# Half groups of 512 queries for the row maxima of two attentions, split by GpSimd and sent part by part

## The chip, the cores and the metric

The kernel runs on one core of a Trainium2 chip. Its engines are named here as the profile names them: PE (TensorE, the matmuls), DVE (VectorE), ACT (ScalarE), POOL (GpSimd), and SP, whose queue issues the DMAs. Each works through its own list of instructions in order; semaphores tie them together. The metric is device time in microseconds (us) of one execution.

## What is computed

Four blocks in a row, each added to x behind a layer norm. Two of them hold the attentions that are changed; the mixture of experts and the state-space block between them are not touched.

```python
x = x + _layernorm(_L0_attn_ref(_layernorm(x), ...))   # causal attention, then a recurrence and an MLP
x = x + _layernorm(_L0_ffn_ref(_layernorm(x), ...))    # 8 experts
x = x + _layernorm(_L1_attn_ref(_layernorm(x), ...))   # selective scan
x = x + _layernorm(_L1_ffn_ref(_layernorm(x), ...))    # attention with key masks
...
scores = jnp.einsum('bhqd,bhkd->bhqk', q, k) / np.sqrt(HD)        # x is (4, 1024, 128), H = 16 heads, HD = 8
scores = jnp.where(causal[None, None], -jnp.inf, scores)
attn = jnp.einsum('bhqk,bhkd->bhqd', jax.nn.softmax(scores), v)
...
l = jnp.where(key_mask[:, None, None, :], logits, -jnp.inf)       # the last block: two masks, pos and ~pos
return jnp.einsum('bhqk,bkhd->bqhd', softmax(l), v)
```

## The kernel before

Both attentions come from one function, `attention(tag, causal)`, run by `run_attention`: the first with a causal mask, the second without one, but with 32 additional query columns for the 5 register tokens. The 4 x 16 heads are worked through as 16 groups (steps) of 4 heads. A group has 1024 queries and 1024 keys. Queries and keys lie in SBUF as bf16 pieces (50 rows a head), two heads beside each other.

For each group two passes are made over the scores.

- **Pass 1, the maxima** (`pe_max`, `dve_max`): PE computes scores with queries on the partitions, 128 queries by up to 512 keys for two heads (an item), into a ring of three PSUM banks `SA`; DVE takes each bank's row maximum (L556) into `m_cat`. `s1` lists the items: 24 in the causal attention (32 of the key halves less those that the mask empties, of 128 to 512 keys), 33 in the second (32 of 512 keys and one, "x", for the register queries, L423).
- **The rows** (`dve_rows`): when all items of a group are in, DVE joins the two key halves (L562), PE turns the 128-by-32 tile round (L412), DVE negates it (L565) and splits it into three bf16 parts by four instructions in a chain (L569 to L576). SP sends the parts by six DMAs (L382) into three additional rows of the queries' tile, so that pass 2 subtracts the maximum inside the matmul.
- **Pass 2** (`pe_scores`, `act_step`, `pe_values`): 16 key blocks of 128 keys in the second attention (8 for each query half, and one block for "x"), 12 in the causal one (4 and 8). Of each, PE computes the scores (L466), ACT the exponentials (L528), PE the products with the values (L497). Before the first of a group PE waits for `m_rows`, once a group.

**The order.** `pe_step` runs over the key blocks: values of block n, some items of pass 1, scores of block n+2, some items. `plan` has two slots a key block and says which items stand in each. While pass 2 works at group g, pass 1 is ahead: items 10 and up of group g+1, an empty place, the rows of g+1, another empty place, and items 0 to 9 of group g+2 (`LEAD = 10`). Ahead of the first step all items of group 0, its rows, and 10 of group 1 are done without pass 2 beside them. At the end there is nothing left to be ahead with: from the rows of the last group on, in step 14, only pass 2 runs.

SP's queue holds in each step, in this order: the stores of the step's first outputs (L391), the rows of g+1 (L382), the loads of keys and queries for g+3 (L372, L373; they wait for the last values of the step, as three buffers are turned over), the store of the last output. In the first attention the weights of the next blocks are loaded by 20 DMAs (L611) behind the rows of group 0. POOL only copies a group's values into place (L658), when the step that frees the buffer has ended.

## Time and profile before

| | us |
|---|---|
| median of 3 runs | 2801.23 (2800.74 to 2801.63) |
| the profiled execution, device time | 2801.85 |
| its span | 2800.1 |
| first attention, first maximum to last copy of an output | 123.9 to 640.5 |
| second attention, the same | 1962.9 to 2724.4 |
| DVE busy, PE busy, ACT busy, POOL busy (whole span) | 2019.7, 2122.3, 1532.7, 439.8 |
| granted clock of PE, mean | 0.902 of 2.4 GHz |

A profile is one execution. Busy time of PE is modelled from its pipelined instructions and can't be read as use of its peak. In a timeline, a row merges instructions of one line that stand together; what is in brackets is the idle time of the engine just before, and who ended it. "x64" counts instructions. In the first column stands the start, in the second the time from the first start to the last end.

### The profile page before, as it was taken

What the parts mean: (1) busy time and instruction counts of PE and PEld (TensorE: products, weight loads), DVE (VectorE), ACT (ScalarE), POOL (GpSimd) and SP (SyncE); (2) the same over time, 40 slices, a digit from 0 to 9 for tenths busy, and PEclk for the clock granted to TensorE, in tenths of its full rate; (3) what the DMA queues carried; (4) which work ended last, traced back from release to release, by engine and by line L of the source; (5) the groups of instructions that cost most, each with busy time, mean ns of one, the idle gap of its engine ahead of it and who ended that gap; (6) DMA issues with size and microseconds to landing.
All of it is one profiled execution on the core that took longest, in us unless ns stands there. A gap on an engine that the chain in (4) does not pass through costs nothing. (4 is left out here: it accounts for less than half of the span.)

```text
span 2800.1 us, 37219 instructions
## 1 busy us (share of the span) xinstructions
PE 2122.3 (76%) x13727; PEld 783.9 (28%) x13727; DVE 2019.7 (72%) x3286; ACT 1532.7 (55%) x2156; POOL 439.8 (16%) x353
## 2 busy tenths in 40 slices
PE   5478888887988483666666666664799999999984
PEld 2233333332433383222222122121122222222212
DVE  3478888863564252795895895994899999999933
ACT  4336666664455262553544554553077777777784
POOL 0100000000000345262261361361000000000000
PEclk8679999998999686898898898897599999999996
DMA  4531111113000021001001001002001010111003
GB/s 126 141 117 45 42 57 45 42 37 101 1 0 0 25 63 48 1 0 45 0 0 45 0 0 45 0 0 62 28 25 38 26 38 27 37 32 36 26 18 92
DMA packets 101101, 105.76 MB, mean 38 GB/s; under 512 B 28408, under 2 KB 72792, under 8 KB 100576
## 3 DMA queue, kind: packets, MB, share of 16 engines
q1 hardware_dynamic: 98880, 99.27, 12.1%
q0 software_dynamic: 2048, 4.20, 0.5%
q8 instruction: 107, 1.75, 0.3%
q14 instruction: 66, 0.54, 0.1%
HBM read 49.25 MB, written 52.56 MB: 36 GB/s over the span
## 5 line engine op out<-in xcount | busy, mean ns | idle before, releaser
L556 DVE TENSOR_REDUCE m_cat<-ps 128x1 f32<-128x512 f32 (+3 forms) x1824 | 1037.1, 628 | 118.6 <-PE ps L435 49.9
L528 ACT ACTIVATE work<-ps 128x1024 f32<-128x1024 f32 (+3 forms) x896 | 786.5, 932 | 438.4 <-PE ps L466 262.8
L435 PE MATMUL ps<-work 50*128 50x512 bf16 (+3 forms) x1792 | 538.5, 380 | 165.6 <-DVE m_cat L556 80.9
L497 PE MATMUL ps<-work 128*32 128x512 f32 (+3 forms) x3584 | 441.4, 565 | 0.9 <-ACT work L528 0.5
L1648 POOL TENSOR_TENSOR work<-work 128x1024 f32<-128x1024 f32 x128 | 301.2, 2353 | 427.4 <-DVE work L1601 412.7
L435 PEld LDWEIGHTS ps<-work 50*128 50x128 bf16 x1792 | 138.8, 93 | 694.9 <-DVE m_cat L556 575.3
L1601 DVE TENSOR_TENSOR_SCAN work<-ps,work 128x512 f32<-128x512 f32 x256 | 315.5, 1251 | 18.6 <-ACT ps L1503 4.3
L466 PE MATMUL ps<-work 53*128 53x512 bf16 (+3 forms) x1792 | 297.3, 360 | 15.7 <-ACT work L528 8.7
L1420 PE MATMUL ps<-work,w_ident 128*128 128x512 f32 x512 | 254.7, 620 | 71.3 <-POOL work L1648 71.0
L1503 ACT ACTIVATE ps<-work,a_neg 128x512 f32<-128x512 f32 x256 | 176.5, 693 | 94.6 <-DVE work L1601 85.4
L1413 PE MATMUL ps<-bc_parts,w_bc_sel 96*128 96x512 bf16 x256 | 82.6, 406 | 130.7 <-ACT work L1509 66.3
L658 POOL COPY work<-v_tok 128x256 f32<-128x256 f32 x32 | 12.6, 400 | 1070.6 <-PE ps L497 1070.6
L1590 DVE TENSOR_TENSOR work<-work,ps 128x1024 f32<-128x1024 f32 x128 | 149.1, 1206 | 5.1 <-PE ps L1413 5.1
L1420 PEld LDWEIGHTS ps<-work,w_ident 128*128 128x128 f32 x512 | 93.5, 193 | 200.2 <-POOL work L1648 127.9
L184 ACT ACTIVATE work<-ps 128x512 f32<-128x512 f32 x72 | 43.0, 597 | 190.8 <-PE ps L172 190.8
L1509 ACT COPY work<-ps 128x1024 f32<-128x1024 f32 x64 | 64.8, 1012 | 150.5 <-PE ps L1413 150.5
L201 DVE TENSOR_TENSOR work<-ps,work 128x512 f32<-128x512 f32 x64 | 44.3, 692 | 127.5 <-ACT work L195 127.5
L466 PEld LDWEIGHTS ps<-work 53*128 53x128 bf16 x1792 | 93.2, 95 | 126.3 <-ACT work L528 91.2
L172 PE MATMUL ps<-work,w_centre_w 128*128 128x512 f32 x128 | 81.2, 768 | 40.2 <-DVE work L820 13.6
L443 PE MATMUL ps<-w_mask_qk_h,w_ident_h 64*128 64x128 bf16 (+1 forms) x1024 | 97.8, 212 | 0.0
L497 PEld LDWEIGHTS ps<-work 128*32 128x32 f32 x3584 | 70.9, 108 | 84.5 <-issue 68.5
L1178 ACT ACTIVATE work<-ps,work 128x128 f32<-128x128 f32 x156 | 44.5, 368 | 69.7 <-PE ps L1139 69.7
(255 smaller groups left out, 2314.3 us busy)
## 6 DMA issues: line engine op xcount, KB each, us to landing
scratch_o<-work SPq DMA_DIRECT2D x64, 256.0 KB, 2.1
work<-scratch_k SPq DMA_DIRECT2D x128, 100.0 KB
work<-scratch_q SPq DMA_DIRECT2D x128, 100.0 KB
scratch_q<-work SPq DMA_DIRECT2D x96, 128.0 KB, 2.4
scratch_k<-work SPq DMA_DIRECT2D x96, 128.0 KB, 2.4
w_W<-in_W SPq DMA_DIRECT2D x2, 2048.0 KB
work<-scratch_o SPq DMA_DIRECT2D x16, 256.0 KB, 4.8
v_tok<-scratch_o SPq DMA_DIRECT2D x16, 256.0 KB, 5.4
```

The source lines that it names most:

```text
L435: mm = nc.tensor.matmul(dst[:, 0:width], q_cols(p, 2 * pr + par, qt * P, P)[rows, :], KP[p][rows, pr, half * CH:half * CH + width], start= ...
L443: mm = nc.tensor.matmul(dst[:, at:width], w["ident_h"][rows, part, :], w["mask_qk_h"][rows, part, 64 * part:P], start=False, stop=part == 1)
L466: mm = nc.tensor.matmul(SB[pr][:, par, off:CH], KP[p][rows, pr, kc * P:(kc + 1) * P], q_cols(p, 2 * pr + par, qh * CH + off, CH - off)[row ...
L497: mm = nc.tensor.matmul(OB[32 * j:32 * j + 32, off:CH], VP[p][:, kc, j, :], src, start=(kc == 0), stop=(kc == lastk[qh]))
L528: nc.scalar.activation(EB[slot_at[n]][pr][:, :, off:CH], SB[pr][:, :, off:CH], ACT.Exp, scale=SCALE).then_inc(sems["exp_done"], 1)
L556: nc.vector.tensor_reduce(dst, SA[(2 * i + par) % 3][:, 0:width], AX.X, ALU.max).then_inc(sems["scores1_read"], 1)
L1413: mm = nc.tensor.matmul(ps[:, bank0 + c, :], w["bc_sel"][:, k, :], bc_parts[:, c * CH:(c + 1) * CH], start=True, stop=True)
L1420: mm = nc.tensor.matmul(ps[:, 4 + 2 * i + c, :], w["ident"][:, :], HC[i][:, c * CH:(c + 1) * CH], start=(k == 0), stop=(k == DS - 1))
L1503: nc.scalar.activation(DA[h], DL[i][:, h * CH:(h + 1) * CH], ACT.Exp, scale=a_neg[:, i * DS + k:i * DS + k + 1]).then_inc(cs["da"], 1)
L1590: nc.vector.tensor_tensor(DBU[i], DU[i], b_rows, ALU.mult).then_inc(cs["dbu"], 1)
L1601: nc.vector.tensor_tensor_scan(hs[:, part], DA[h], DBU[i][:, part], hs[:, CH - 1:CH] if h else 0.0, ALU.mult, ALU.add).then_inc(cs["half"], 1)
L1648: nc.gpsimd.tensor_tensor(HC[i], HS[k % 2][i], CR[k % 2], ALU.mult).then_inc(cs["hc"], 1)
```

## The change

**Two units a group.** Pass 1 is cut into units of 512 queries: `s1` lists first all items of queries 0 to 511 (both pairs of heads), then those of 512 to 1023. In the causal attention unit 0 has 8 items and unit 1 has 16; in the second 17 (with "x" as the last) and 16. Each unit has its own joining, turn, negation, split and rows, and pass 2 waits for the rows of a query half only when it comes to that half. `m_cat`, `m_neg` and `m_parts` get a copy for each parity of units.

**The turn in the ring.** The turned tile takes a place of its own in the ring of three banks, behind the first item of the next unit: DVE joins the halves, reduces the next item's two banks, and negates the turned tile behind them; PE turns between that item and the following one.

**The split** goes from DVE to POOL (`pool_split`), and SP sends each part when it is there. On POOL the split of a group's unit 1 stands behind the copy of values, which waits for the end of the step before.

**The spread.** `plan` now spreads the items of a group evenly over the slots with no empty places (24 over 24, and 33 over 34), and `LEAD` counts from item 0 of group 0: 28 items are done ahead of the first step in either attention.

**Places.** The queries' tile is laid out half by half, so a query load writes two runs of 512 columns for each row, and not one of 1024. In SP's queue the rows of a group's unit 1 stand at the head of its step, those of the next group's unit 0 where the rows stood.

```diff
+            UNITS = 2
+            s1, NI = [], []
+            for unit in range(UNITS):
+                for pr in range(2):
+                    for qt in range(unit * QT // UNITS, (unit + 1) * QT // UNITS):
...
-            LEAD = 10
+            LEAD = NP1 + 4 if causal else NI[0] + 11
             plan = [[] for _ in range(2 * NQ)]
-            items = [(1, i) for i in range(LEAD, NP1)] + [None, (1, NP1), None] + [(2, i) for i in range(LEAD)]
-            for n, item in enumerate(items):
-                if item:
-                    plan[n * 2 * NQ // len(items)].append(item)
+            for n in range(NP1):
+                plan[n * 2 * NQ // NP1].append(divmod(LEAD + n, NP1))
+
+            RING = NU + UNITS
+            TURN = 2
...
-            def sp_rows(sp, gi, p):
-                sp.wait_ge(sems["m_split"], gi + 1)
+            def sp_rows(sp, gi, p, unit):
+                v = UNITS * gi + unit
                 for t in range(3):
+                    sp.wait_ge(sems["m_part"], 3 * v + t + 1)
                     for r in (HR + t, RT + HR + t):
...
             def sp_step(sp, gi, p, rows, load):
+                if UNITS == 2:
+                    sp_rows(sp, gi, p, 1)
                 for o in range(NO - 1):
                     sp_store(sp, gi, o)
                 if rows:
-                    sp_rows(sp, gi + 1, (p + 1) % NB)
+                    sp_rows(sp, gi + 1, (p + 1) % NB, 0)
...
+                unit, at = part_of(i)
+                if at == 1 and gi + unit > 0:
+                    pe_turn(pe, *before(gi, unit))
...
             def pe_scores(pe, gi, p, k, n):
-                if n == 0:
-                    pe.wait_ge(m_rows[p], k * MROWS)
                 qh, kc, off, diag = s2[n]
+                if kc == 0 and qh < UNITS:
+                    pe.wait_ge(m_rows[qh][p], k * MROWS)
...
+                if at == 0 and v > 0:
+                    dve_turned(dve, *before(gi, unit))
+                if at == NI[unit] - 1:
+                    dve.wait_ge(sems["scores1_read"], gi * NU + 2 * i + 2)
+                    nc.vector.tensor_tensor(m_col[:, 0:NM[unit]], m_cat[:, v % 2, 0, 0:NM[unit]],
+                                            m_cat[:, v % 2, 1, 0:NM[unit]], ALU.max).then_inc(sems["m_ready"], 1)
...
+            def pool_split(pool, gi, p, unit):
...
+                pool.wait_ge(sems["m_read"], v + 1)
+                nc.gpsimd.tensor_copy(parts[0], neg).then_inc(sems["m_part"], 1)
+                pool.wait_ge(sems["m_part"], 3 * v + 1)
+                nc.gpsimd.tensor_tensor(rest, neg, parts[0], ALU.subtract).then_inc(sems["m_chain"], 1)
...
-                    for g in range(NB, GROUPS):
-                        pool.wait_ge(sems["pv_done"], (g - NB + 1) * NQ)
-                        pool_v(pool, g, g % NB)
+                    for g in range(GROUPS):
+                        t["pool_split"](pool, g, g % NB, 0)
+                        if 0 < g <= GROUPS - NB:
+                            pool.wait_ge(sems["pv_done"], g * NQ)
+                            pool_v(pool, g + NB - 1, (g - 1) % NB)
+                        if t["UNITS"] == 2:
+                            t["pool_split"](pool, g, g % NB, 1)
```

**DVE, second attention, one group in the middle.** A row is one line's instructions in a stretch. Before:

```order
L556 TENSOR_REDUCE m_cat<-ps 128x1 x66
L562 TENSOR_TENSOR m_col<-m_cat 128x33
L565 TENSOR_SCALAR m_neg<-ps 40x128
L569 CAST m_parts<-m_neg 40x128
L571 TENSOR_TENSOR m_neg<-m_neg,m_parts 40x128
L574 CAST m_parts<-m_neg 40x128
L576 TENSOR_TENSOR m_parts<-m_neg,m_parts 40x128
```

With the change, the same reductions (L606, 66 in all), joinings (L612) and negations (L618):

```order
L606 TENSOR_REDUCE m_cat<-ps 128x1 x32
L612 TENSOR_TENSOR m_col<-m_cat 128x17
L606 TENSOR_REDUCE m_cat<-ps 128x1 x2
L618 TENSOR_SCALAR m_neg<-ps 40x128
L606 TENSOR_REDUCE m_cat<-ps 128x1 x30
L612 TENSOR_TENSOR m_col<-m_cat 128x16
L606 TENSOR_REDUCE m_cat<-ps 128x1 x2
L618 TENSOR_SCALAR m_neg<-ps 40x128
```

The chain of four has left DVE, and between each joining and its negation stand two reductions.

**PE, second attention, ahead of its first step.** Maxima (L435, "x" L423), turn (L412), scores of pass 2 (L466) before:

```order
L435 MATMUL ps<-work 128x512 x64
L423 MATMUL ps<-work 32x512 x8
L412 MATMUL ps<-w_ident,m_col 128x128
L435 MATMUL ps<-work 128x512 x20
L466 MATMUL ps<-work 128x512 x8
```

With the change (maxima L485, "x" L475, turn L454, scores L515):

```order
L485 MATMUL ps<-work 128x512 x32
L475 MATMUL ps<-work 32x512 x8
L485 MATMUL ps<-work 128x512 x2
L454 MATMUL ps<-w_ident,m_col 128x128
L485 MATMUL ps<-work 128x512 x20
L515 MATMUL ps<-work 128x512 x8
```

An item is two matmuls of maxima, so 28 items stand ahead of pass 2's scores where 43 stood.

**PE, second attention, step 15, after block 2's scores** (L515; values L546). With the change the last items of group 15 stand here:

```order
L546 MATMUL ps<-work 32x512 x4
L485 MATMUL ps<-work 128x512 x2
L515 MATMUL ps<-work 128x512 x4
L485 MATMUL ps<-work 128x512 x2
L546 MATMUL ps<-work 32x512 x4
L485 MATMUL ps<-work 128x512 x2
L515 MATMUL ps<-work 128x512 x4
L454 MATMUL ps<-w_ident,m_col 128x128
L546 MATMUL ps<-work 32x512 x4
L515 MATMUL ps<-work 128x512 x4
```

Before, no maxima stood in step 15 at all; the last ones were in step 14, about two thirds through.

## Rows read from the trace of the kernel before

**Rows 1.** Windows of one step each: PE, PEld, DVE, ACT, POOL busy; clock; DMA.
```profile
193.62:223.56 29.94, 26.48 (x325) 11.03 (x328) 25.23 (x54) 18.91 (x27) 0.40 (x1) 1.00 0.16 49
2152.18:2196.50 44.32, 40.89 (x363) 10.44 (x361) 42.34 (x72) 33.24 (x37) 0.40 (x1) 1.00 0.11 34
```

**Rows 2.** A window ahead of the second attention's first step, the same columns.
```profile
1980.00:1985.00 5.00, 4.24 (x8) 0.71 (x7) 4.69 (x8) 0.00 (x0) 0.00 (x0) 0.50 0.00 0
```

**Rows 3.** Timeline of DVE, start of the second attention: start, us, what.
```profile
1962.93 44.43 DVE L556 TENSOR_REDUCE m_cat<-ps 128x1 f32<-128x512 f32 x64 [8.12 <-PE ps L435]
...
2011.77 13.79 DVE L556 TENSOR_REDUCE m_cat<-ps 128x1 f32<-128x512 f32 x20
```

**Rows 4.** Timeline of DVE, one step of the second attention.
```profile
2152.18 39.71 DVE L556 TENSOR_REDUCE m_cat<-ps 128x1 f32<-128x512 f32 x64 [0.69 <-PE ps L435]
2192.39 1.29 DVE L556 TENSOR_REDUCE m_cat<-ps 128x1 f32<-128x512 f32 x2 [0.50 <-PE ps L423]
2193.71 0.19 DVE L562 TENSOR_TENSOR m_col<-m_cat 128x33 f32<-128x33 f32 x1
2194.39 0.28 DVE L565 TENSOR_SCALAR m_neg<-ps 40x128 f32<-40x128 f32 x1 [0.48 <-PE ps L412]
...
2195.53 0.28 DVE L576 TENSOR_TENSOR m_parts<-m_neg,m_parts 40x128 bf16<-40x128 f32 x1
2196.50 39.71 DVE L556 TENSOR_REDUCE m_cat<-ps 128x1 f32<-128x512 f32 x64 [0.68 <-PE ps L435]
```

**Rows 5.** Timeline of ACT, second attention: steps 0, 14, 14 to 15, the last copy.
```profile
2024.70 3.77 ACT L528 ACTIVATE work<-ps 128x1024 f32<-128x1024 f32 x4 [70.86 <-PE ps L466]
...
2647.46 1.94 ACT L528 ACTIVATE work<-ps 128x1024 f32<-128x1024 f32 x2 [0.56 <-PE ps L466]
...
2680.27 11.63 ACT L528 ACTIVATE work<-ps 128x1024 f32<-128x1024 f32 x12 [1.14 <-PE ps L466]
...
2723.77 0.58 ACT L541 COPY work<-ps 128x512 f32<-128x512 f32 x1 [1.19 <-PE ps L497]
```

**Rows 6.** Timeline of DVE, first attention, items 0 to 9 of group 1.
```profile
156.34 0.47 DVE L556 TENSOR_REDUCE m_cat<-ps 128x1 f32<-128x128 f32 x2
...
159.86 3.11 DVE L556 TENSOR_REDUCE m_cat<-ps 128x1 f32<-128x512 f32 x6 [0.39 <-PE ps L443]
...
167.38 1.02 DVE L556 TENSOR_REDUCE m_cat<-ps 128x1 f32<-128x384 f32 x2 [0.16 <-PE ps L443]
```

**Rows 7.** Timeline of ACT, first attention: steps 0, 14, 15, the last copy.
```profile
167.97 3.51 ACT L528 ACTIVATE work<-ps 128x1024 f32<-128x1024 f32 x4 [52.58 <-PE ps L473]
...
589.74 1.94 ACT L528 ACTIVATE work<-ps 128x1024 f32<-128x1024 f32 x2 [1.52 <-PE ps L473]
...
617.78 1.94 ACT L528 ACTIVATE work<-ps 128x1024 f32<-128x1024 f32 x2 [1.93 <-PE ps L473]
...
639.89 0.58 ACT L541 COPY work<-ps 128x512 f32<-128x512 f32 x1 [0.55 <-PE ps L497]
```

**Rows 8.** Timeline of DVE, first attention, the joining in a step.
```profile
220.81 0.19 DVE L562 TENSOR_TENSOR m_col<-m_cat 128x32 f32<-128x32 f32 x1
```

**Rows 9.** Timeline of SP's queue, first attention: rows, first load, store.
```profile
282.81 3.68 SPq L382 DMA_DIRECT2D work<-m_parts  x6
291.52 0.30 SPq L372 DMA_DIRECT2D work<-scratch_k  x1
...
294.49 8.70 SPq L391 DMA_DIRECT2D scratch_o<-work  x2
```

**Rows 10.** View of line L391, the store issued at 294.49.
```profile
DMA to landing us min/median/max: 4.2/4.2/4.2
```

**Rows 11.** Timeline of PE, first attention: the scores of block 4 begin.
```profile
299.78 0.38 PE L466 MATMUL ps<-work 53*128 53x512 bf16 x1
```

**Rows 12.** Groups of POOL's instructions: count, busy us, mean ns, idle before.
```profile
L1323 POOL COPY work<-work 128x132 f32 x39 | 11.6, 297 | 0.0
...
L1017 POOL TENSOR_SCALAR work<-w_w_x 128x128 f32<-128x128 f32 x1 | 0.5, 544 | 89.1 <-POOLq L95 89.1
```

More of the change, by code:

```diff
@@ L268, in build @@
         NB = 3
-        QW = GH * S + GH * XQ
+        QW = 2 * GH * (CH + XQ)
         RT = 64
@@ L283, in build, with q_cols, q_halves @@
         assert 2 * S * 7 >= NB * QW
-        def q_cols(p, j, at, n):
-            return QF[p][:, j * S + at:j * S + at + n]
         def x_cols(p, j):
-            return QF[p][:, GH * S + j * XQ:GH * S + (j + 1) * XQ]
+            return QF[p][:, GH * CH + j * XQ:GH * CH + (j + 1) * XQ]
         def attention(tag, causal):
             NX = 0 if causal else 1
-            s1 = []
-            for pr in range(2):
-                for qt in range(QT):
-                    for half in range(2):
-                        width = min(CH, P * (qt + 1) - CH * half) if causal else CH
-                        if width > 0:
-                            s1.append((pr, qt, half, width, causal and width == P * (qt + 1) - CH * half))
-            if NX:
-                s1.append(("x", None, None, CH, False))
+            Q_HALF = (0, GH * CH + NX * GH * XQ)
+            def q_cols(p, j, at, n):
+                at = Q_HALF[at // CH] + j * CH + at % CH
+                return QF[p][:, at:at + n]
+            def q_halves(p, j):
+                return QF[p][:, 0:2 * Q_HALF[1]].rearrange("p (h n) -> p h n", h=2)[:, :, j * CH:(j + 1) * CH]
+            UNITS = 2
[3 more added lines that the diff above has]
+                    for qt in range(unit * QT // UNITS, (unit + 1) * QT // UNITS):
+                        for half in range(2):
+                            width = min(CH, P * (qt + 1) - CH * half) if causal else CH
+                            if width > 0:
+                                s1.append((pr, qt, half, width, causal and width == P * (qt + 1) - CH * half))
+                if NX and unit == 0:
+                    s1.append(("x", None, None, CH, False))
+                NI.append(len(s1) - sum(NI))
             NP1 = len(s1)
@@ L328, in attention @@
             NEX = ex_at[-1] + 2
-            assert len(regular) % 2 == 0 and NU % 3 == 0
+            assert len(regular) % 2 == 0
             def after_scores(n, pr):
@@ L356, in attention @@
             s_xrows = [sem(f"{tag}_xrows{p}") for p in range(NB)]
-            m_rows = [sem(f"{tag}_m_rows{p}") for p in range(NB)]
+            m_rows = [[sem(f"{tag}_m_rows{unit}{p}") for p in range(NB)] for unit in range(UNITS)]
             o_stored = [sem(f"{tag}_o_stored{q}") for q in range(NO)]
@@ new lines, in pool_split @@
+            def pool_split(pool, gi, p, unit):
+                v = UNITS * gi + unit
+                neg, rest = (m_neg[:, v % 2, i, :] for i in range(2))
+                parts = [m_parts[:, v % 2, p, t, :] for t in range(3)]
+                pool.wait_ge(sems["m_read"], v + 1)
+                nc.gpsimd.tensor_copy(parts[0], neg).then_inc(sems["m_part"], 1)
+                pool.wait_ge(sems["m_part"], 3 * v + 1)
+                nc.gpsimd.tensor_tensor(rest, neg, parts[0], ALU.subtract).then_inc(sems["m_chain"], 1)
+                pool.wait_ge(sems["m_chain"], v + 1)
+                nc.gpsimd.tensor_copy(parts[1], rest).then_inc(sems["m_part"], 1)
+                pool.wait_ge(sems["m_part"], 3 * v + 2)
+                nc.gpsimd.tensor_tensor(parts[2], rest, parts[1], ALU.subtract).then_inc(sems["m_part"], 1)
@@ L580, in dve_step @@
+            def dve_step(dve, gi, ahead):
                 for n in range(NQ):
@@ L626, in _ @@
                 def _(pe):
-                    for i in range(NP1 + 1):
-                        t["pe_max"](pe, 0, 0, 1, i)
                     for i in range(LEAD):
-                        t["pe_max"](pe, 1, 1, 1, i)
+                        t["pe_max"](pe, i // NP1, i // NP1, 1, i % NP1)
                     for n in range(2):
@@ L645, in _ @@
                     nc.vector.memset(KP[0], 1.0).then_inc(s_init[0], 1)
-                    dve.sem_inc(sems["scores1_read"], 1)
-                    for i in range(NP1 + 1):
-                        t["dve_max"](dve, 0, 0, i)
                     for i in range(LEAD):
-                        t["dve_max"](dve, 1, 1, i)
+                        t["dve_max"](dve, i // NP1, i % NP1)
                     for g in range(GROUPS):
-                        t["dve_step"](dve, g, g % NB, ahead[g])
+                        t["dve_step"](dve, g, ahead[g])
                 def pool_v(pool, gi, p):
```

111 lines of the change are left out of this document (60 added, 51 removed).

## The prediction

> **What bounds the kernel now.** I read the windows first. One step of the second attention takes 44.32 us, and DVE is busy in 42.34 of them; in a step of the first it is busy in 25.23 of 29.94, PE in 26.48, ACT in 18.91 [rows 1]. So in the second attention DVE's list is the step. The timeline of DVE gives its parts: 64 reductions without a gap (39.71), 0.50 idle ahead of item "x", 1.29 for its two, and from 2193.68 to 2196.50 a passage of 2.82 for the rows, in which the joining takes 0.19, the wait for PE's turn 0.48, the negation 0.28, the chain of four 1.14 (2194.67 to 2195.81) and a wait for PE's next item 0.68 [rows 4]. In the first attention the passage lasts from 220.78 to the window's end at 223.56, 2.78 us [rows 1, 8]; the other idle time of DVE (29.94 - 25.23 less the passage's 1.3, so 3.4 us) is spread over waits for PE, and no engine alone is the step.
>
> Then the two ends. Ahead of the first step only pass 1 runs, at a granted clock of 0.50 (1.2 GHz) [rows 2]: 32 items take 44.43 us, 1.39 each [rows 3], where in a step one takes 39.71/32 = 1.24 [rows 4]. At the other end DVE has nothing to do from step 14's rows on, and ACT alone sets the pace: 12 exponentials in 11.63 us without a gap [rows 5]. Work taken out of the start and put behind step 14's rows costs little there, since DVE idles.
>
> **The change part by part.** The sum is made against the profiled execution, 2801.85 us, which is 0.6 above the median of the runs.
>
> Start of the second attention: 15 items fewer, 15 x 1.39 = 20.8, and the chain of four (1.1) is gone; one turn stays. First exponential 21.9 us earlier than 2024.70 [rows 3, 5]. What hides the new path to pass 2's first scores (turn, split, six DMAs of unit 0): ten items, 13.9 us. If that cover were gone, each us of lateness would cost one.
>
> Start of the first attention: the four items that now stand ahead of the step are the first four of group 1, done by 159.86 + 1.29 = 161.15; before, the tenth ended at 168.40 [rows 6]. That is 7.25 less, less the chain's 1.1, plus one more turn, between 0.5 and 1.7 (below): -7.0. The weights' DMAs are now issued some 20 us earlier, and group 0's rows of unit 1 stand behind them in SP's queue; these are wanted four blocks after the first exponential, so I put them at nothing.
>
> The price of a turn. The instructions that stay are a joining and a negation, 0.47, with gaps 0.5: the lower end, if all waits hide. The upper end is the old passage without its chain, 2.82 - 1.14 = 1.7. In the second attention two reductions of 1.24 together now stand between joining and negation, against an old wait of 0.48, so I am near the lower end, and add 0.3 because one bank of three is held by the turned tile and the next item must wait for it: 0.8. Then a step is 39.71 + 1.29 + 0.50 + 2 x 0.8 = 43.1; I take 43.2 (ends 42.5 and 44.9).
>
> Second attention: from the first exponential to step 14's are 622.76 us, 14 x 44.32 + 2.3 [rows 5]. Now 14 x 43.2 + 2.3: -15.7. Step 14 lasted 42.5 (2647.46 to 2689.96, the last two of the twelve being step 15's first) since DVE had stopped; now it is a full step: +0.7. Step 15 lasted 34.4 to 2724.35; its first 2.5 blocks now have two items each beside them, 2 x 1.24 us and not ACT's 1.94: +1.5. Its unit 1 rows have 4.5 blocks at 1.94, 8.7 us, for some 6 us of turn, split, issue and landing: no cost. Together -21.9 - 15.7 + 0.7 + 1.5 = -35.4.
>
> First attention: one turn follows a 512 wide item and is hidden as above (0.5), the other follows item 0, 128 wide, whose two reductions take 0.47 [rows 6], while PE has the scores of a block to do first: the old price, 1.7. A step is 29.94 - 2.78 + 2.2 = 29.4 (ends 28.2 and 30.6). From 167.97 to 589.74 are 14 steps and 2.6 [rows 7]: 14 x 0.54 = -7.5. Step 14, 28.04 before, +0.4; step 15, 22.7 to 640.47, +0.5 for unit 1's rows. Together -7.0 - 7.5 + 0.4 + 0.5 = -13.6.
>
> The even spread moves items from wide to narrow key blocks in the first attention; the old plan already had about one to a slot, and I give it nothing by itself.
>
> Split on POOL: no row shows these four instructions there. A copy of 132 columns took 297 ns, an operation of 128 columns 544 [rows 12]: at most 2 x 0.3 + 2 x 0.54 = 1.7 us a unit. POOL works 0.40 us in a step [rows 1]. In the first attention the split of unit 1 stands behind the copy of values, so 2.1 us after the last values; SP comes to these rows only after eight loads, 2.97 us, and a store of about another 0.3, like a load [rows 9]. Cost nothing; with that cover gone, up to 2 us a step.
>
> The Trainium skill speaks against this move: its page GPSIMD Engine Reference (section "Performance versus the Vector engine") has GpSimd about 1.96 times slower in a two-input elementwise operation and keeps "use DVE for elementwise" as the rule. By it, with the chain exposed at twice 1.14 us for 64 units and not 32, the sum would be 110 us worse. The rows do not bear that out for this place: DVE is the full engine and POOL the empty one.
>
> The sum: -35.4 - 13.6 = -49.0, so 2752.9 as profiled, 2752 against the median.
>
> **The rivals.** *Turns are not hidden.* PE works in order, and the turn may come late behind values or scores each time; then both turns cost 1.7. Steps of 44.9 and 30.6: -29 at the starts, +9 and +9 in the steps, +3 at the ends: -8, 2793. For it: in both old passages DVE waited for the turn. Against: in the old order nothing was put between.
>
> *Rows of unit 1 land late in the first attention.* PE's scores of block 4 now wait for them, with its later items and all of DVE queued behind. SP issues them after loads and store. From the last values (291.52, where the loads begin) to block 4's scores are 8.26 us [rows 9, 11]. Loads and store take 3.3, six issues 3.7 at most, and a store behind loads landed after 4.2 [rows 9, 10]: 11.2, late by 2.9. The item in front covers 1.3, so 1.6 a step, 15 times: +24, 2776. Against it: the loads' data have mostly passed when the last row is issued, and 16 partitions should be issued faster than 32.
>
> *The other side.* The same place, if the query loads, now in twice as many runs, take twice as long on the DMA engines. The store behind them then lands after 8.4 and not 4.2, the rows at 15.4, 5.8 beyond what is covered, in the 13 steps that load: +76, 2828. It decides from 49/13 = 3.8 us uncovered a step, rows landing 13.3 us after the last values. Against it: only the query half of the loads changes, and the bytes stay.
>
> *The change does not shorten the start*, because the first scores wait for rows all the same: rows of unit 0 would have to take 14 us; the old six took 3.7 to issue and at most 4.2 to land. By some us at most: 2757.
>
> **How the numbers follow.** Forecast 0.66; turns not hidden 0.14; late rows 0.12; the other side 0.05; the start held 0.03. The two ends of the turn's price in both attentions give 2726 and 2793. The range 2733 to 2787 leaves out most of the second case, the fourth and the lowest twentieth of the first. Faster by over 0.2% (5.6 us, about what a measurement of this kernel can tell from no change) is all but the other side and part of the unhidden turns: 0.91; within 0.2% 0.04; slower 0.05.
>
> **What would show it.** In the changed profile: first exponentials at about 161 and 2003 - 14 = 1989 (the second attention starts 14 earlier); steps of 43.2 and 29.4; DVE's negations with under 0.3 us of idle time before them in the second attention; last copy 34 to 36 us after step 15's first exponential; no wait of the scores for rows. It is wrong if PE waits for DMAs from m_parts, if the negations wait as long as before, or if the clock rises later after the first step begins than it did.

## The result, and the profile after

The changed kernel is slower: 2820.93 us (median of 4 runs, 2819.40 to 2822.64) against 2800.98 for the kernel before beside it, a ratio of 1.0075 with a 95% interval of 1.0058 to 1.0093. The prediction was 2752, and its range ended at 2787. The profiled execution has a span of 2820.8, 20.7 more than before. The two attentions went opposite ways, which the exponentials and copies of ACT's timeline show (what the page calls L579 and L592 are the exponentials L528 and the copies of before):

| us | before | after | difference | predicted |
|---|---|---|---|---|
| first exponential, first attention | 167.97 | 157.84 | -10.1 (2.3 of it earlier than the attention's start) | -7.0 |
| from there to its last copy's end | 472.50 | 527.43 | +54.9 | -6.6 |
| from there to the second attention's first exponential | 1384.23 | 1366.25 | -18.0 | -21.9 |
| from there to the second attention's last copy's end | 699.65 | 691.76 | -7.9 | -13.5 |
| the rest of the span | 75.75 | 77.52 | +1.8 | 0 |

The third row also holds the blocks between the attentions; the part of it that belongs to the second attention's start is 20.5 (below). So the second attention gave 28.4 of the 35.4 us that were forecast, and the whole loss lies in the steps of the first. Outside the attentions the changes (-2.3, +2.5 and +1.8) come to 2.0 in sum; no run explains them.

A step of the first attention took 29.94 [rows 1]; now it takes some 34. First one such step, from one copy of the first query half's output to the next; then the stretch in which pass 2 goes over from a step's first query half to its second, that is, around key block 4's scores and the turn of the next group's unit 0, by windows (start:end, length, busy time of each engine with its count of instructions, PE's granted clock as a share of 2.4 GHz, share and rate of the DMA engines):

```profile
202.47:236.32 33.85, 29.07 (x324) 11.25 (x322) 24.88 (x52) 19.01 (x27) 3.17 (x10) 0.85 0.13 42
...
298.00:302.00 4.00, 0.40 (x2) 0.09 (x1) 1.92 (x4) 0.00 (x0) 0.00 (x0) 0.73 0.29 97
302.00:305.00 3.00, 2.42 (x21) 0.83 (x23) 0.77 (x3) 1.70 (x2) 0.51 (x2) 0.50 0.01 1
305.00:308.00 3.00, 3.00 (x20) 0.89 (x20) 2.04 (x4) 2.65 (x4) 0.90 (x3) 0.50 0.26 95
308.00:311.00 3.00, 3.00 (x24) 0.87 (x20) 1.68 (x4) 1.20 (x2) 0.00 (x0) 0.65 0.03 5
311.00:314.00 3.00, 2.86 (x30) 0.65 (x22) 2.70 (x6) 2.62 (x3) 0.00 (x0) 1.00 0.01 1
```

Two things stand there. From 298 to 302 PE does next to nothing, and ACT and POOL nothing. And behind it, from 302 to about 310, PE runs at a granted clock of 0.50, 1.2 GHz, in a step in which the kernel before had 1.00 throughout [rows 1]. What PE waits for is in its timeline (start, time to the last end, work; in brackets the idle time before and its releaser):

```profile
302.58 1.03 PE L515 MATMUL ps<-work 53*128 53x512 bf16 x4 [4.19 <-DMA work<-m_parts]
303.55 0.47 PE L454 MATMUL ps<-w_ident,m_col 128*128 128x128 f32 x1
```

The scores of key block 4 (L515) wait 4.19 us for the DMAs from `m_parts`, the rows of unit 1; the turn of the next group's unit 0 (L454) is queued behind them, and DVE behind the turn:

```profile
289.89 0.17 DVE L612 TENSOR_TENSOR m_col<-m_cat 128x16 f32<-128x16 f32 x1
289.99 0.48 DVE L606 TENSOR_REDUCE m_cat<-ps 128x1 f32<-128x128 f32 x2
290.55 0.28 DVE L618 TENSOR_SCALAR m_neg<-ps 40x128 f32<-40x128 f32 x1
...
298.58 0.17 DVE L612 TENSOR_TENSOR m_col<-m_cat 128x16 f32<-128x16 f32 x1
298.68 1.28 DVE L606 TENSOR_REDUCE m_cat<-ps 128x1 f32<-128x512 f32 x2
304.06 0.28 DVE L618 TENSOR_SCALAR m_neg<-ps 40x128 f32<-40x128 f32 x1 [4.10 <-PE ps L454]
```

Unit 1's own turn is no trouble: its negation at 290.55 starts without a wait. POOL splits it by 293.32, and the four instructions take 1.64 us from the first start to the last end:

```profile
291.34 0.40 POOL L711 COPY work<-v_tok 128x256 f32<-128x256 f32 x1 [19.78 <-PE ps L546]
291.68 0.29 POOL L627 CAST m_parts<-m_neg 40x128 bf16<-40x128 f32 x1
...
292.90 0.42 POOL L633 TENSOR_TENSOR m_parts<-m_neg,m_parts 40x128 bf16<-40x128 f32 x1
```

SP, however, is then in the middle of the loads. A step later, in SP's queue (the time is that of issuing):

```profile
325.63 0.30 SPq L412 DMA_DIRECT2D work<-scratch_k  x1
325.98 0.82 SPq L414 DMA_DIRECT2D work<-scratch_q  x1
326.84 0.50 SPq L412 DMA_DIRECT2D work<-scratch_k  x1
327.39 0.78 SPq L414 DMA_DIRECT2D work<-scratch_q  x1
...
330.88 0.48 SPq L434 DMA_DIRECT2D scratch_o<-work  x1
331.41 3.73 SPq L425 DMA_DIRECT2D work<-m_parts  x6
```

The loads begin with the last values, at 325.63. Eight of them are issued by 330.84, in 5.2 us, where the eight of before took 2.97 [rows 9]: a load of queries now takes 0.75 to 0.82 to issue, and the three loads of keys that stand behind one, which are not changed, 0.50 and not 0.33. The rows are issued from 5.78 to 9.51 us after the last values. In the 11 such places between 210 and 600 us the scores start 10.7 to 12.3 us after them, in most 1.2 us after the sixth issue; they were due at 7.1 (291.31 to 298.39). The waits are 3.6 to 5.2 us, 3.9 in the mean, and one stands in every step that loads:

```profile
PE ps L515 <- DMA work<-m_parts: 42.7, 11, 5.2
DVE m_neg L618 <- PE ps L454: 41.7, 11, 5.2
```

(Engine, line waited for, total, number and longest wait, 210 to 600 us.)

In the second attention the timeline of DVE shows what a turn costs there:

```profile
2187.47 6.28 DVE L606 TENSOR_REDUCE m_cat<-ps 128x1 f32<-128x512 f32 x10 [0.53 <-PE ps L485]
2193.78 0.17 DVE L612 TENSOR_TENSOR m_col<-m_cat 128x16 f32<-128x16 f32 x1
2193.88 1.28 DVE L606 TENSOR_REDUCE m_cat<-ps 128x1 f32<-128x512 f32 x2
2195.07 0.27 DVE L618 TENSOR_SCALAR m_neg<-ps 40x128 f32<-40x128 f32 x1
2195.64 18.65 DVE L606 TENSOR_REDUCE m_cat<-ps 128x1 f32<-128x512 f32 x30 [0.29 <-PE ps L485]
```

From the end of one reduction, 2193.75, to the start of the next but two, 2195.64, are 1.89, of which 1.24 are the two reductions between: 0.65 a turn. Against the passage of 2.82 of before [rows 4] stand two of these, and one new wait of 0.53 a step. A step takes 43.57 ("x" exponentials at 2639.37 and 2682.94), where it was 44.32 [rows 1].

### The profile page after: what moved, and what is told of

Read it like the earlier page. It is cut to its first block and busy times, and to the rows that moved or that the text cites. A ratio compares the mean times of both kernels' runs of the same rounds, so it can differ in the third digit from the quotient of the medians.

```text
span 2820.8 us, 37729 instructions
## 1 busy us (share of the span) xinstructions
PE 2135.6 (76%) x13759; PEld 788.6 (28%) x13759; DVE 2002.3 (71%) x3222; ACT 1533.4 (54%) x2156; POOL 530.2 (19%) x609
## 3 DMA queue, kind: packets, MB, share of 16 engines
q0 software_dynamic: 2048, 4.20, 0.5%
q8 instruction: 107, 1.75, 0.3%
## 5 line engine op out<-in xcount | busy, mean ns | idle before, releaser
L606 DVE TENSOR_REDUCE m_cat<-ps 128x1 f32<-128x512 f32 (+3 forms) x1824 | 1046.0, 628 | 140.1 <-PE ps L485 87.7
L579 ACT ACTIVATE work<-ps 128x1024 f32<-128x1024 f32 (+3 forms) x896 | 785.0, 931 | 456.5 <-PE ps L515 310.0
L485 PE MATMUL ps<-work 50*128 50x512 bf16 (+3 forms) x1792 | 511.1, 384 | 129.2 <-DMA work<-scratch_q 54.2
L546 PE MATMUL ps<-work 128*32 128x512 f32 (+3 forms) x3584 | 454.1, 580 | 0.7 <-ACT work L579 0.5
L515 PE MATMUL ps<-work 53*128 53x512 bf16 (+3 forms) x1792 | 294.6, 378 | 64.2 <-DMA work<-m_parts 53.0
L485 PEld LDWEIGHTS ps<-work 50*128 50x128 bf16 x1792 | 134.6, 94 | 679.8 <-DVE m_cat L606 542.1
L1477 PE MATMUL ps<-work,w_ident 128*128 128x512 f32 x512 | 264.0, 643 | 68.7 <-POOL work L1705 68.7
L627 POOL CAST m_parts<-m_neg 40x128 bf16<-40x128 f32 x64 | 18.3, 286 | 757.6 <-DVE m_neg L618 757.6
L515 PEld LDWEIGHTS ps<-work 53*128 53x128 bf16 x1792 | 91.8, 97 | 139.9 <-DMA work<-m_parts 57.6
L172 PE MATMUL ps<-work,w_centre_w 128*128 128x512 f32 x128 | 77.4, 740 | 39.4 <-DVE work L877 13.5
L546 PEld LDWEIGHTS ps<-work 128*32 128x32 f32 x3584 | 72.3, 110 | 82.1 <-issue 56.9
```

The source lines that it names most:

```text
L485: mm = nc.tensor.matmul(dst2[par][:, 0:width], q_cols(p, 2 * pr + par, qt * P, P)[rows, :], KP[p][rows, pr, half * CH:half * CH + width], ...
L515: mm = nc.tensor.matmul(SB[pr][:, par, off:CH], KP[p][rows, pr, kc * P:(kc + 1) * P], q_cols(p, 2 * pr + par, qh * CH + off, CH - off)[row ...
L546: mm = nc.tensor.matmul(OB[32 * j:32 * j + 32, off:CH], VP[p][:, kc, j, :], src, start=(kc == 0), stop=(kc == lastk[qh]))
L579: nc.scalar.activation(EB[slot_at[n]][pr][:, :, off:CH], SB[pr][:, :, off:CH], ACT.Exp, scale=SCALE).then_inc(sems["exp_done"], 1)
L606: nc.vector.tensor_reduce(dst, SA[bank_at(gi, i, par) % 3][:, 0:width], AX.X, ALU.max).then_inc(sems["scores1_read"], 1)
L1477: mm = nc.tensor.matmul(ps[:, 4 + 2 * i + c, :], w["ident"][:, :], HC[i][:, c * CH:(c + 1) * CH], start=(k == 0), stop=(k == DS - 1))
```

## The experiments

The theory (Q): the first attention's loss is the wait for unit 1's rows, they are late because SP issues them behind eight loads and a store, and the wait costs twice, once itself and once by PE's clock (C). Rivals: the split on POOL (P), the loads' data in the DMA engines (R), two units being dearer by themselves (U). Each time stands beside runs of the kernel before on the same chip; those medians lie between 2796.5 and 2799.7. A ratio can differ a little from the quotient of the two medians, as it leaves out some of the runs. Lines of code are those of the changed kernel.

### Whose loss it is

```diff
-        run_attention("b", True, ...)          # first attention, changed
+        run_attention_before("b", True, ...)   # first attention, all functions of the kernel before
```

> The first attention is that of the kernel before (one unit a group, split on VectorE, old layout and old order), the second that of the changed kernel. From the traces: from the clearing of the keys' tile to the last copy of an output the second attention took 771.3 us before and 742.9 after. If the two attentions don't act on each other, 2801 - 28.4 = 2773; the whole loss of the changed kernel, 48 us over this, then lies in the first attention. If the second attention's gain hung on something of the first (where its end leaves the clock, or the queue), the time is nearer 2801.

Measured 2772.87, ratio 0.9908 (0.9892 to 0.9925). The sum of the two traces was 2773. No action of the attentions on each other shows; the second's part of the change is a gain of 26 us by the ratio (21 to 30), 28 by the traces, and the changed kernel lies 48 above this one, by its first attention.

### The split on POOL

```diff
                         t["pool_split"](pool, g, g % NB, 0)
+                        if causal:
+                            t["pool_split"](pool, g, g % NB, 1)
                         if 0 < g <= GROUPS - NB:
                             pool.wait_ge(sems["pv_done"], g * NQ)
                             pool_v(pool, g + NB - 1, (g - 1) % NB)
-                        if t["UNITS"] == 2:
+                        if not causal:
                             t["pool_split"](pool, g, g % NB, 1)
```

> First attention only: GpSimd splits unit 1 ahead of its copy of the values, so some 2 us earlier; SP's queue is unchanged. Theory Q: the parts wait for SP, not SP for the parts; no change, 2820 within 3. Rival P (the split on GpSimd, behind the copy, makes the rows late): the scores' wait of 4.2 us shrinks by 2 or goes, a step is 2 to 5 us shorter, 26 to 66 us in all: 2755 to 2795.

Measured 2821.28, ratio 1.0091 (1.0074 to 1.0108). The waits are as before (42.5 us in 11). The parts wait for SP, not SP for the parts: rival P falls.

### The rows ahead of the loads, and amid them

```diff
                 if rows:
                     sp_rows(sp, gi + 1, (p + 1) % NB, 0)
+                    if causal:
+                        sp_rows(sp, gi + 1, (p + 1) % NB, 1)
                 if load:
                     sp.wait_ge(sems["pv_done"], gi * NQ + NQ)
                     sp_load(sp, gi + NB, p)
```

(And the rows of unit 1 leave the head of the step there, those of group 0 go ahead of the first step; POOL's order is that of the run above.)

> First attention only: the rows of unit 1 of group g+1 are issued in step g right behind those of unit 0, so ahead of the eight loads and the last store, and GpSimd splits both units ahead of its copy of the values. Theory Q (SP's queue: the rows come late because their issue stands behind eight loads, 5.2 us, and a store, 0.5): block 4's scores wait for no rows, DVE's negation behind them waits under 0.5 us instead of 4.1, PE's granted clock stays at 1.00 through the step, a step takes 29.4 us instead of 34.45, 13 x 5.05 = 66 us less: about 2755. Rival U (two units are dearer by themselves: a second turn, joining and negation a step): the wait only moves to the turns, a step stays above 33: 2805 to 2821. Rival R (transfers of the loads delay whatever is in flight): the loads are issued some 4 us later and are wanted a step later, no cost; by it this run is as fast as by Q, and the run with the rows amid the loads tells them apart.

Measured 2763.92 (2754.86 to 2772.96), ratio 0.9861 (0.9845 to 0.9878). No wait of L515's scores for rows is left, nor one of DVE's negation, and 57 us are back, not 66. U falls. The rest is in the steps: eight of thirteen take 30.65, the others 29.0 to 30.2, and they differ by PE's clock. Two steps of this kernel; then three windows around block 4's scores where the slow one begins, and two around them where the quick one begins:

```profile
264.73:295.39 30.66, 28.82 (x324) 11.46 (x322) 24.81 (x52) 19.11 (x27) 3.13 (x10) 0.89 0.14 46
324.64:353.64 29.00, 26.62 (x324) 11.01 (x325) 24.74 (x53) 19.11 (x26) 3.44 (x11) 0.98 0.16 49
261.00:264.00 3.00, 2.34 (x21) 0.85 (x13) 2.73 (x6) 1.67 (x2) 0.17 (x1) 0.94 0.38 126
264.00:267.00 3.00, 3.00 (x26) 1.17 (x28) 2.20 (x6) 2.12 (x4) 1.24 (x4) 0.50 0.69 246
267.00:270.00 3.00, 3.00 (x17) 0.65 (x11) 1.35 (x4) 1.19 (x2) 0.00 (x0) 0.50 0.11 34
321.00:324.00 3.00, 2.34 (x23) 0.86 (x21) 2.86 (x7) 1.40 (x2) 0.00 (x0) 1.00 0.43 143
324.00:327.00 3.00, 2.66 (x33) 1.08 (x31) 2.47 (x7) 2.82 (x4) 1.41 (x4) 1.00 0.68 231
```

So here the clock falls without a long wait: PE's waits between 210 and 600 us are 85, of 0.4 us at most, for banks that DVE reads. The Trainium skill (TensorE: Matmul & The Clock Gate, "A second HAM failure mode: psum-queue depth-cycling") describes a kernel whose engine idles shortly and often for PSUM banks and whose clock goes up and down with it; the trace agrees in so far as 0.50 from 264 to 270 stands behind such waits. It doesn't bear them out as the cause: at 323.31 and 323.90 PE waits the same 0.21 and 0.37 as at 263.04 and 263.63, is as busy (2.34 of 3 us), and the clock stays at 1.00.

The second run issues the rows behind four of the eight loads (`sp_load` over heads 0 and 1, `sp_rows` of unit 1, `sp_load` over heads 2 and 3):

> First attention only: the rows of unit 1 are issued behind four of the eight loads, and the other four loads and the last store behind them; GpSimd splits unit 1 ahead of the values' copy. Theory Q: they are issued 2.6 + 0.5 = 3.1 us earlier, so the scores of block 4 wait 4.2 - 3.1 = 1.1 us, and PE's clock may or may not fall on so short a wait: a step of 30.5 to 33, 2768 to 2800. Rival R (what makes the rows late is the loads' data on the DMA engines, which are then half in flight in front of them and half right behind them): the rows need as long to land as before, the wait falls by under 1.5 us: 2800 or more.

Measured 2767.51, ratio 0.9901 (0.9884 to 0.9917). One passage in SP's queue and PE's timeline:

```profile
402.42 0.30 SPq L412 DMA_DIRECT2D work<-scratch_k  x1
...
404.16 0.78 SPq L414 DMA_DIRECT2D work<-scratch_q  x1
404.99 3.71 SPq L425 DMA_DIRECT2D work<-m_parts  x6
```

```profile
409.89 0.60 PE L520 MATMUL ps<-work 53*128 53x512 bf16 x4 [0.38 <-DMA work<-m_parts]
```

The rows are issued 2.57 after the last values and not 5.78, and the scores start at 7.47 and not 10.69: 3.2 us earlier by 3.2 us of the queue, though the data of four loads are just in flight. In both kernels the scores start 1.2 us after the sixth issue ends. The same 1.2 stands in nearly every one of the 13 places of both kernels. That is what Q says, and R has nothing left. The wait of 0.38 is one of the short ones: where an issue is held up it is 0.7 to 1.5. The early steps, mostly behind waits of about 1.1 us or more, take 30.2 to 31.6 us at a clock of 0.88 to 0.90, the later ones 28.2 to 29.5 mostly at 1.00.

### The price of the loads' issue

```diff
-                    src = scratch_q[gi * GH + j, :, :].rearrange("r (h n) -> r h n", h=2)
-                    sp.dma_start(q_halves(p, j)[r:r + HR, :, :], src).then_inc(loaded[p], 16)
+                    for h in range(2):     # first attention only
+                        sp.dma_start(q_cols(p, j, h * CH, CH)[r:r + HR, :],
+                                     scratch_q[gi * GH + j, :, h * CH:(h + 1) * CH]).then_inc(loaded[p], 16)
```

> The changed kernel with each query load of the first attention sent as two DMAs of one half (50 pieces of 1 KB each) instead of one DMA of 50 x 2 pieces: the same bytes and pieces, twelve issues a step instead of eight, the rows behind them as in the changed kernel. It measures the slope on the suspected wait. Theory Q (SP's issuing time): the wait of block 4's scores changes by just as much as the twelve issues take longer or shorter than the eight (5.2 us). At 0.33 us an issue (a load of 50 pieces in the kernel before) they take 4.0: the wait falls from 4.2 to 3.0 and the time by 13 x 1.2 = 16 us, to 2805; at 0.5 an issue they take 6.0: plus 10, 2831. Rival R (the data of the loads in the DMA engines): pieces and bytes are the same, the wait stays at 4.2 whatever SP shows, 2820 within 3.

Measured 2811.22, ratio 1.0036 (1.0024 to 1.0048), 10 us less than the changed kernel. Twelve issues can be faster than eight:

```profile
458.28 0.30 SPq L412 DMA_DIRECT2D work<-scratch_k  x1
458.62 0.70 SPq L417 DMA_DIRECT2D work<-scratch_q  x2
459.37 0.33 SPq L412 DMA_DIRECT2D work<-scratch_k  x1
...
462.76 0.34 SPq L438 DMA_DIRECT2D scratch_o<-work  x1
463.15 3.68 SPq L429 DMA_DIRECT2D work<-m_parts  x6
```

Here the rows begin 4.87 us after the last values, the scores at 9.78, and the wait is 2.69. In other steps an issue is held up and they begin as late as 6.49; over 11 places the mean is 5.45 against 5.86 in the changed kernel, and the mean wait 3.3 against 3.9. Size and sign follow Q; the gain is less than the undisturbed steps show.

### What the wait costs beside itself

The rows stay late, but PE is kept busy in front of its wait:

```diff
+                if causal and kc == 0 and qh == 1 and 1 <= gi <= GROUPS - NB:
+                    wait_count(pe, sems["exp_done"], gi, NEX, after_scores(n, 0))
+                    for i in range(16):        # 28 in the second run
+                        rows = slice(RT * (i % 2), RT * (i % 2) + HR)
+                        nc.tensor.matmul(SB[0][:, i % 2, 0:CH], KP[p][rows, 0, 0:P],
+                                         q_cols(p, i % 2, CH, CH)[rows, :], start=True, stop=True)
                 if kc == 0 and qh < UNITS:
                     pe.wait_ge(m_rows[qh][p], k * MROWS)
```

> The changed kernel, its queue and its late rows untouched. In steps 1 to 13 of the first attention PE does 16 matmuls of 512 columns (16 x 0.22 = 3.5 us at full clock) into the free scores bank ahead of its wait for unit 1's rows; block 4's scores overwrite them. Theory C (the wait costs twice: its own 3.6 to 4.2 us, and the clock, which falls to 0.50 behind it for some 6 us): PE isn't idle, the clock stays at 1.00, the rows come no earlier; a step takes 28.5 + 3.8 = 32.3 instead of 34.1, 13 x 1.8 = 23 us less: 2797. Rival S (the 1.9 us a step beyond the wait are not the clock's: the passage itself, the buffers' order): the time stays at 2821 or goes above.

Measured 2813.52, ratio 1.0046 (1.0030 to 1.0061). I had taken 0.22 us for a matmul; two ran at once, the 16 took 2.11 us, and 1.9 to 3.2 us of idle time remained. The wait wasn't filled, so the run doesn't decide between C and S. In 12 of its 13 places the granted clock of the next 10 us was under 1.00; in the thirteenth, behind a rest of 1.87, it held.

> As the run with 16 filling matmuls, with 28: there the 16 took only 2.1 us (two at once, 0.13 each), PE stood still for another 1.9 to 3.2 us, and the granted clock fell to 0.50 all the same, so that run did not make the condition it was to test. 28 take 3.7 us and reach to where the rows land. Theory C (the wait costs its own 3.6 to 4.2 us and then the clock): the clock stays at 1.00 behind the rows in most steps, the rows come no earlier, a step takes about 32.3 instead of 34.1 to 34.5: 2795 to 2800. Rival S (what a step loses beyond the wait isn't the clock's): steps stay at 34, 2820 or above. If the wait is as short but steps still exceed 32.5, the clock's rows say whether it fell.

Measured 2800.09, ratio 1.0005 (0.9995 to 1.0014): 21 us of the loss are gone, with the rows as late as ever. Where the rest of the wait was 0.59 to 1.13 (seven of thirteen places) the next 10 us ran at full clock; of the six rests of 1.36 to 1.75 they did behind one (1.39). Three of the rests are 0.59, 1.36 and 1.75; two of them in PE's timeline, and the three windows behind them:

```profile
299.36 0.60 PE L521 MATMUL ps<-work 53*128 53x512 bf16 x4 [0.59 <-DMA work<-m_parts]
...
365.11 0.39 PE L521 MATMUL ps<-work 53*128 53x512 bf16 x2 [1.75 <-DMA work<-m_parts]
```

```profile
299.36:309.36 10.00, 9.28 (x94) 3.12 (x94) 7.93 (x16) 8.19 (x10) 1.41 (x4) 1.00 0.09 30
331.60:341.60 10.00, 9.66 (x79) 2.89 (x79) 7.18 (x15) 8.12 (x9) 1.40 (x4) 0.83 0.09 30
365.10:375.10 10.00, 9.69 (x66) 2.95 (x66) 5.77 (x13) 6.59 (x8) 1.41 (x4) 0.66 0.08 30
```

In the same 10 us PE begins 94 matmuls in the first and 66 in the third. From the scores to the last values of the step are 20.75 us in the first case (299.36 to 320.11) and 23.11 in the third (365.11 to 388.22); in the changed kernel they are 23.05 (302.58 to 325.63; 22.3 to 23.3 in twelve steps, 23.04 in the mean). In this run they are 20.8 in every step in which the clock held and 21.7 to 23.2 in the others, with the same instructions. So the fall of the clock costs 2.3 us a step of the changed kernel, beside 3.9 of the wait.

### The turn's place

On top of the rows ahead of the loads:

```diff
-            TURN = 2
+            TURN = 4 if causal else 2     # turned tile behind two items; bank_at, pe_max, dve_max follow it
```

> On top of the run with the rows ahead of the loads: in the first attention the turned tile takes its place in the ring behind the second item of the next unit and not behind the first. Seen there: behind the turn at a step's end PE waits twice (0.21 and 0.37 us) for the two short reductions of item 0, right then its granted clock falls to 0.50 and stays so for some 6 us of the next step, in steps of 30.65; in the steps without this fall (28.2 to 29.0) it is 1.00 throughout. Theory C (these waits at the weakly filled end of the step cost the clock): with two more banks' work between them the waits shrink, the clock holds in most steps, a step takes 28.5 to 29.2: 2740 to 2750. Rival D (the clock falls on account of something that this doesn't touch, such as what PE does over the whole step or the DVE-bound 512 wide items): steps stay at 30.6, 2762 within 5.

```diff
-            LEAD = NP1 + 4 if causal else NI[0] + 11
+            LEAD = NP1 + 8 if causal else NI[0] + 11
```

> On top of the run with the rows ahead of the loads: in the first attention pass 1 runs four items further ahead (32 for 28), so both turns, and the wide items, stand two key blocks earlier in a step; four narrow items (128 to 384 wide) more ahead of the first step, some 4 us. Theory C: the turn of unit 1 leaves the step's end, where PE has the shortest work, the clock holds, a step takes 28.5 to 29.2: with 4 us more at the start 2745 to 2755. Rival D (the fall of the clock belongs to the step's end and the loads, not to the turn): steps stay at 30.6, and the time is 4 us over the 2764: 2768.

Measured 2746.28, ratio 0.9811 (0.9794 to 0.9827), and 2749.42, ratio 0.9822 (0.9806 to 0.9839). Steps are 28.47, with 3 of 13 between 29.3 and 29.7, and 28.68. In the first of the two kernels, the place of block 4's scores and the 28.47 us that follow:

```profile
257.00:260.00 3.00, 2.06 (x27) 0.93 (x26) 2.80 (x8) 3.00 (x4) 0.85 (x3) 1.00 0.44 132
260.00:288.47 28.47, 26.14 (x326) 10.61 (x323) 24.54 (x53) 18.99 (x27) 3.18 (x10) 1.00 0.17 53
```

The times are theory C's, its account isn't. The place is not a step's end and the item not item 0: the turn at 262.52, behind which the clock fell, is that of unit 0, and the item behind it is item 9, 128 wide, a third of the way into the step, where block 4's scores stand. Unit 1's turn, at 253.82 near the step's end, has no wait behind it. And the waits have not shrunk. PE still waits (0.58 before item 9's second bank), and between 210 and 600 us its waits for banks are 90 with 25.6 us in all, against 85 with 20.3 in the kernel above, and yet the clock holds in ten of thirteen steps; with the lead of 32 they are 91 with 25.0, and it holds in all. Both edits move both turns, the second every item too. They keep the clock; which property of the old order loses it, these runs don't show.

### The second attention's lead

> On top of the run with the rows ahead of the loads: in the second attention pass 1 runs 26 items ahead instead of 28, so two items fewer stand ahead of the first step (2 x 1.39 = 2.8 us), and the rows of unit 1 are ready two items later in each step, which still leaves about 8 us. Theory Q: first exponential of the second attention 2.8 us earlier, its steps unchanged at 43.57, 2761. Rival: the rows of unit 1 land behind block 9's scores, which then wait in each of 16 steps: over 2770.

(`NI[0] + 9` for `NI[0] + 11`.) Measured 2761.80, ratio 0.9869 (0.9853 to 0.9886). From the clearing of the keys' tile to the first exponential are 48.45 us instead of 51.30, to the last copy 0.7 more: 2.1 gained, less than this base's own spread in the first attention, where the same code took 477.6 us in one trace and 467.1 in the other, by how often the clock fell.

All three edits together:

> The three edits that helped, together: first attention with unit 1's rows ahead of the loads and its turned tile behind two items, second attention 26 items ahead. The second attention's start gained 2.8 us by the last of them and gave 0.7 back behind it; if they add up: 2746.3 - 2.1 = 2744.

Measured 2744.20 (2741.14 to 2746.69), ratio 0.9804 (0.9790 to 0.9817). This is the lowest median, 2.0% below the kernel before and 2.7% below the changed one. From the run with the later turn alone (0.9811) its interval doesn't set it apart, so that the 2 us of the lead add up is consistent with the times and not shown by them.

> As the run with all three edits, but the second attention 24 items ahead. Unit 1's joining then stands at slot 8 of 34, its turn at slot 10, 1.3 us a slot; split, six issues and landing take 1.7 + 3.7 + 1.2 = 6.6 us, 5 slots, so the rows land at slot 15 to 16, just when block 9's scores are due. If they still make it: another 2 us less, 2742. If they are late by a us, that costs 15 to 16 us: 2760, and PE's clock may fall as well.

Measured 2771.61, ratio 0.9899 (0.9884 to 0.9914): the rows are late again, now in the second attention. Two of the waits:

```profile
2315.25 0.61 PE L519 MATMUL ps<-work 53*128 53x512 bf16 x4 [1.29 <-DMA work<-m_parts]
2337.29 0.60 PE L519 MATMUL ps<-work 53*128 53x512 bf16 x4 [1.29 <-DMA work<-m_parts]
```

The first stands ahead of block 9's scores and is for unit 1's rows, the second ahead of block 0's of the next step, for unit 0's. Unit 0's, which I had not worked out, are the more frequent: they are late in 15 steps, by 1.2 to 1.3 us, unit 1's in seven, by 0.8 to 1.3. Behind 20 of these 22 waits the clock of the next 10 us was 1.00. Between its first exponential and last copy the attention takes 721.5 us instead of 692.3.

## Why the prediction was wrong

*What bounds the kernel, the two starts, the second attention*: right in the mechanism, with the second attention's steps gaining 0.75 us each instead of 1.1. The first exponential there came 20.5 us nearer to the clearing of the tile (51.17 for 71.65), forecast 21.9; the missing 1.3 is the first item, 11.2 us after the clearing and not 9.9, with loads of queries ahead of it that take 0.76 to 0.85 us to issue instead of 0.33; that these are the whole 1.3, no run shows. The first attention's start gained 7.8 beside 7.0. The step is 43.57, forecast 43.2: the turns were dearer to my account than they are, 0.8 against 0.65, but the new wait of 0.53 was missing. Together the second attention gave 28.4 of 35.4, and the run with the old first attention agrees (21 to 30).

*The split on POOL*: 1.64 us a unit, at most 1.7 forecast, and hidden. The chain took 1.14 on DVE, so POOL is 1.4 times slower here, on 128 columns. The Trainium skill's 1.96 (GPSIMD Engine Reference, "Performance versus the Vector engine"), measured on 2048 elements, was not reached. Since the chain is hidden, the sum of 110 us that took it as exposed didn't come.

*The first attention's turn*: the price was too high, 2.2 a step where 1.2 was measured. In the run with the rows ahead the turns cost about 0.6 each (unit 1's from 253.50 to 254.54 less its reductions): the 0.5 for the one behind a wide item was about right, the 1.7 for the one behind item 0 was three times too much. With the rows in time and the clock at 1.00 a step takes 28.5 to 28.7, not the 29.4 of the sum.

*The step that failed* is the wait for unit 1's rows in the first attention, which the sum puts at nothing ("cost nothing", and no wait in the step of 29.4), with the late rows as a rival at 0.12. PE waiting for DMAs from `m_parts` was the prediction's own first sign of being wrong. That rival had the right place, and its own sum was nearly right for the landing: 11.2 us after the last values, measured 10.7 (loads and store 5.8 where I had 3.3, six issues 3.7 as bounded, landing 1.2 where I had 4.2: two errors that cancelled). It was wrong in the other number: block 4's scores were due at 7.1 us after the last values, and not at 8.26 + 1.3 = 9.6. I had taken the distance from the step of before and credited one more item as cover. But in the traces seven items of pass 1 stand between the last values and block 4's scores where eight stood, so the distance shrank by 1.2 us instead of growing by 1.3. So it is late by 3.9 in the mean and not by 1.6. And the price of a wait was set equal to its length. The clock adds 2.3, a term that no line of the prediction has. In full: from block 4's scores to the last values 23.05 (20.75 and the clock's 2.3), from there to where the next are due 7.1, the wait 3.9: 34.05, against a measured mean of 33.95 (13 steps from 169.45 to 610.75).

*The rival on the other side* gave 2828, and 2821 came, but not by its mechanism. It had the transfers of the loads twice as long on the DMA engines; the scores start 1.2 us after the sixth issue with the loads' data in flight or not. What doubled was SP's time to issue a load of queries (0.33 to 0.78). It named the right edit and the wrong resource; that its number came near is luck. The chances, 0.12 and 0.05, were argued down with "the loads' data have mostly passed" and "16 partitions should be issued faster": the first was true (in the step of 291.31 the DMA engines are 5% busy from 300 to 301 us, and the sixth issue ends at 301.37) and the second false (3.72 for six, 3.68 from 32 partitions), and neither touches the fact that SP must first issue eight loads.

*Turns not hidden* didn't occur, except as a consequence of the late rows. *The start held* didn't occur either.

## What to carry to other kernels

When work is cut into parts and sent part by part, work out for every part the instant at which its consumer wants it in the new order, not the old, and put against it the queue that issues it, instruction by instruction; a part that stands behind bulk loads in one queue is late by their issue time, however small it is. Put small urgent transfers ahead of bulk loads with slack: that turned +0.75% into -1.4% here. Price a wait of PE by itself plus what the clock takes afterwards, and read the granted clock of the stretch behind each wait.

## What the runs showed of the hardware

- A DMA of 50 rows takes SP 0.33 us to issue as one run a row and 0.75 to 0.82 as two, and then an unchanged DMA issued behind it takes 0.50 (in the first attention). The same bytes as two DMAs of one run take 0.70 to 0.71 together where no issue is held up, and leave the neighbours at 0.33. Six small DMAs from 16 partitions take 3.7, as long as from 32 [rows 9].
- The data of bulk loads in front of them didn't delay the small DMAs: the consumer started 1.2 us after the last issue ended, with four loads issued ahead of it or eight. Over all DMAs of rows of the changed kernel, from the start of an issue to landing are 1.8 us in the median, 5.2 at most.
- PE's clock in the 10 us behind a wait for rows, over seven of these kernels: behind all 48 waits of 2.3 us and more it was under 1.00, behind nine of the eleven from 1.36 to 1.87, behind seven of the 25 from 1.08 to 1.31, and behind two of the 21 under 1 us. So the length of a wait doesn't settle it alone. A fall cost up to 2.6 us of a step, 2.3 in the mean of the changed kernel.
- Behind waits of at most 0.4 for banks it fell in some steps and not in others, in one and the same code and with PE equally busy (2.34 of 3 us at 261 and at 321). The six runs of that kernel lie between 2755 and 2773 us, the two slowest at a mean clock of 0.892, the two fastest at 0.899 and 0.901. What decides there stays open.
